# Expert layer of a transformer block: weights of the choice stored in the gathered rows, expert weights and pads loaded block by block

**Trace summary.** One profiled execution on the slowest core, in us unless ns is written; L12 is line 12 of the kernel. 1 busy time (PEld: TensorE's weight loads), 2 busy tenths in 40 slices (PEclk: granted clock), 3 DMA queues, 4 the chain that ended last, 5 costly groups with the idle time before them and its releaser, 6 DMA issues.

```text
span 1189.9 us, 24535 instructions
## 1 busy us (share of the span) xinstructions
PE 913.4 (77%) x7421; PEld 837.1 (70%) x7421; DVE 867.7 (73%) x2260; ACT 624.1 (52%) x1248; POOL 685.5 (58%) x985
## 2 busy tenths in 40 slices
PE   3388999999999999871004888999999999467563
PEld 3376888888888888761003878999989999466563
DVE  7255788888888888853022889888887887289997
ACT  1336677777777777551012666666666666222220
POOL 6322236666666667577300788888888888322223
PEclk9888999999999999985555999999999999677875
DMA  3397778899989998432397545666656663567783
GB/s 121 48 108 104 117 127 178 183 180 181 189 181 179 179 178 172 136 121 106 133 378 232 162 142 155 183 181 190 182 170 186 170 177 76 198 235 262 275 284 111
DMA packets 148658, 204.40 MB, mean 172 GB/s; under 512 B 19779, under 2 KB 125485, under 8 KB 148528
## 3 DMA queue, kind: packets, MB, share of 16 engines
q1 hardware_dynamic: 122768, 147.47, 52.1%
q0 software_dynamic: 21408, 51.18, 13.8%
q10 hardware_dynamic: 4352, 4.20, 1.0%
HBM read 96.52 MB, written 80.80 MB: 149 GB/s over the span
## 4 chain that ended last, share of the span: by engine, by line
issue 18%; POOL 12%; SPq 5%; DVE 4%; DMA 4%; PE 4%; ACT 3%; POOLq 0%; DVEq 0%; ACTq 0%
POOL yk_scratch L1111 7%; SPq L1045 3%; PE ps_gu L1344 2%; DMA xin<-xs_scratch 2%; POOL ids L1103 2%; POOL wres L1127 2%; POOL wres L1131 2%; ACT y_sb L1158 1%; DMA yk_scratch<-y_sb,ids 1%; SPq L1044 1%; DVE wres L1249 1%; ACT wres L1138 1%; DMA wres<-h_scratch 1%; DVE act L1281 1%; DVE wres L1313 1%
## 5 line engine op out<-in xcount | busy, mean ns | idle before, releaser
L1344 PE MATMUL ps_gu<-x_hi,gu_s 128*96 128x256 f32 x1272 | 288.3, 311 | 57.3 <-DVE act L1325 49.0
L1111 POOL DMA_INDIRECT yk_scratch<-y_sb,ids x254 | 269.4, 1061 | 69.6 <-issue 53.7
L1344 PEld LDWEIGHTS ps_gu<-x_hi,gu_s 128*96 128x96 f32 x1272 | 205.5, 180 | 59.9 <-issue 44.8
L303 POOL DMA_INDIRECT xs_scratch<-rows,slot_u x192 | 193.0, 1005 | 59.2 <-issue 54.6
L595 DVE TENSOR_REDUCE mx<-ps 128x2 f32<-128x512 f32 x256 | 175.0, 685 | 71.2 <-PE ps L822 68.9
L452 ACT ACTIVATE pt<-ps 128x512 f32<-128x512 f32 x256 | 153.0, 608 | 84.8 <-PE ps L836 80.2
L1344 PE MATMUL ps_gu<-x_lo,gu_s 128*96 128x256 f32 x636 | 191.9, 302 | 0.0
L834 PE MATMUL ps<-q_st,k_st 128*128 128x256 f32 x512 | 140.8, 297 | 7.5 <-ACT pt L452 6.8
L1358 PE MATMUL ps_x<-ident,xin 128*128 128x128 f32 x508 | 81.4, 284 | 78.0 <-DMA xin<-xs_scratch 64.2
L836 PE MATMUL ps<-nmx,sel 128*128 128x256 f32 x512 | 134.0, 283 | 0.0
L1344 PE MATMUL ps_y<-wd_s,a_hi 96*128 96x256 f32 x636 | 121.5, 285 | 5.9 <-DVE a_lo L1328 3.9
(11 more groups left out here) (196 smaller groups left out, 2075.9 us busy)
## 6 DMA issues: line engine op xcount, KB each, us to landing
xin<-xs_scratch SPq DMA_DIRECT2D x127, 264.0 KB
wres<-yk_scratch SPq DMA_DIRECT2D x16, 1536.0 KB, 6.9
xs_scratch<-padt SPq DMA_DIRECT2D x33, 264.0 KB, 2.5
q_st<-qk_hi SPq DMA_DIRECT2D x64, 128.0 KB
k_st<-qk_hi SPq DMA_DIRECT2D x64, 128.0 KB
q_st<-qk_lo SPq DMA_DIRECT2D x64, 128.0 KB
k_st<-qk_lo SPq DMA_DIRECT2D x64, 128.0 KB
wres<-in_wall SPq DMA_DIRECT2D x1, 5120.0 KB, 27.0
```

The lines of the kernel that those rows point to most:

```text
L303: g.indirect_dma_start(out=xs_dram, out_offset=bass.IndirectOffsetOnAxis(ap=slot_u[:, n.p, j, k:k + 1], axis=0), in_=rows[:, n.p, j, k], i ...
L1111: g.indirect_dma_start(out=yk_dram, out_offset=bass.IndirectOffsetOnAxis(ap=ids[:, c % IB, i:i + 1], axis=0), in_=y_sb[:, c % YB, i], in_o ...
L1344: ins = t.matmul(out, a, b, start=start and i == 0, stop=stop and i == len(terms) - 1)
```

**Timings so far.**

- median of 3 runs: 1190.08 us (1188.99 to 1191.96)
- the profiled execution: 1191.65 us, span 1189.9 us
- busy share of the span: PE 77%, VectorE (DVE) 73%, GpSimd (POOL) 58%, ScalarE (ACT) 52%
- attention stage: 0 to 587 us
- first transposes of a block of the expert stage: 627.03 us
- shared expert and token stage: from about 1030 us to the end
- one load of a block, one pad: 264 KB each
- GpSimd's two operations per batch in the token stage: 1.27 and 1.34 us each

**Reference program.**

```python
scores = sigmoid(x @ gate_w)                       # x: [4096, 256], 32 experts
topk_w, topk_i = top_k(scores, 6)
topk_w = topk_w / (sum(topk_w) + 1e-20)
act = silu(x @ wg[e]) * (x @ wu[e])                # 96 channels for each expert e
routed = sum over the 6 chosen e of topk_w * (act @ wd[e])
shared = silu(x @ sg) * (x @ su) @ sd
out = x1 + gb * (routed + shared)
```

**Modification.**

1. VectorE writes the normalized weight of each choice into column 257 of the row that is scattered, where the separate tile `wk_all` was written before.
2. In the expert stage VectorE takes row number and weight out of the loaded block; GpSimd took the row number alone.
3. ScalarE multiplies by the weight as it copies the result out of PSUM, now in two instructions of 128x256 where one of 128x512 was.
4. In the token stage the sum has five additions of 128x512 on VectorE and a sixth, of the results 4 and 5, on GpSimd, where VectorE had twelve multiply-adds of 128x256.
5. SyncE asks for the weights of eight experts at the start and for four more at every fourth block; pads are written one per block, three ahead. A pad's source is one row of 264 numbers in each partition, read twice.
6. The splits of the weights go by two experts up to expert 8, two such steps ahead of the blocks, and by one after that.
7. Each expert gets at least one block.

```diff
...
                     ge(pool, s["ids_put"], n.done())
+                    ge(pool, s["wk_done"], n.done())
...
                     dve.wait_ge(s["routed"], n5.done(len(ROUTED), ROUTED["kinv"]))
-                    v.tensor_tensor(wk_all[:, bass.ds(n5.n * TT, TT)], top[:, :, 0:TOPK],
+                    ge(dve, s["rows_set"], 1)
+                    ge(dve, xs_stored[n5.p], n5.pair * 16 * TT * TOPK)
+                    v.tensor_tensor(rows[:, n5.p, :, :, WKC], top[:, :, 0:TOPK],
...

-        GROUPS = ((0, 4), (4, 8), (8, 16), (16, E))
-        AHEAD = 8
-        XB, YB, IB = 4, 3, 8
+        GROUPS = [(0, 2), (2, 4)] + [(e, e + 4) for e in range(4, E, 4)]
+        SPLITS = [(e, e + 2) for e in range(0, 8, 2)] + [(e, e + 1) for e in range(8, E)]
+        XB, YB, IB, PB = 4, 3, 8, 8
...
         def _(sp):
-            for g, (e0, e1) in enumerate(GROUPS):
+            def weights(g):
+                e0, e1 = GROUPS[g]
                 sp.dma_start(wres[:, e0:e1, WCOL:2 * WCOL], wall[e0:e1].rearrange("j p c -> p j c"))\
                     .then_inc(w_loaded[g], 16)

-            def pads(e0, e1):
-
-                for e in range(e0, e1):
-                    at = sp.value_load(pad_at[0:1, e:e + 1], min_val=e * ER, max_val=e * ER + TOK)
-                    sp.dma_start(xs_dram[bass.ds(at, SB)].rearrange("(i q) c -> q i c", q=P), padt[:])\
-                        .then_inc(pads_stored[group_of(e)], 16)
+            def pad(e):
+
+                at = sp.value_load(pad_at[0:1, e:e + 1], min_val=e * ER, max_val=e * ER + TOK)
+                sp.dma_start(xs_dram[bass.ds(at, SB)].rearrange("(i q) c -> q i c", q=P),
+                             padt[:].unsqueeze(1).broadcast_to([P, TT, RW]))\
+                    .then_inc(pads_stored[e % PB], 16)

             def load(j):

                 at = sp.value_load(tab[0:1, 1, j:j + 1], min_val=0, max_val=E * EB)
-                for g, (e0, e1) in enumerate(GROUPS):
-                    if j == e0:
-                        sp.wait_ge(pads_stored[g], 16 * (e1 - e0))
+                if j < E:
+                    sp.wait_ge(pads_stored[j % PB], 16 * (j // PB + 1))
                 ge(sp, s["xT_ready"], j - XB + 1)
-                ge(sp, s["ids_done"], j - XB + 1)
+                ge(sp, s["iw_done"], j - XB + 1)
                 sp.dma_start(xin[:, j % XB], xs_dram[bass.ds(at * SB, SB)].rearrange("(i q) c -> q i c", q=P))\
                     .then_inc(x_loaded[j % XB], 16)

+            for g in range(3):
+                weights(g)
             sp.wait_ge(s["tab_ready"], 2)
-            pads(0, 8)
+            for e in range(3):
+                pad(e)
             for j in range(N):
-                if 8 + 4 * j < E:
-                    pads(8 + 4 * j, 12 + 4 * j)
+                if j + 3 < E:
+                    pad(j + 3)
                 load(j)
+                for g, (e0, e1) in enumerate(GROUPS):
+                    if e0 == j + 8:
+                        weights(g)
...

-            def take_ids(j):
-
-                pool.wait_ge(x_loaded[j % XB], 16 * (j // XB + 1))
-                g.tensor_copy(ids[:, j % IB].unsqueeze(2), xin[:, j % XB, :, IDC:IDC + 1].bitcast(U32))\
-                    .then_inc(s["ids_done"], 1)
-
             def scatter(c):

                 pool.wait_ge(s["y_done"], c + 1)
-                pool.wait_ge(s["ids_done"], c + 1)
+                pool.wait_ge(s["iw_done"], c + 1)
                 for i in range(TT):
                     g.indirect_dma_start(out=yk_dram,
-                                         out_offset=bass.IndirectOffsetOnAxis(ap=ids[:, c % IB, i:i + 1], axis=0),
+                                         out_offset=bass.IndirectOffsetOnAxis(
+                                             ap=iw[:, c % IB, i, 0:1], axis=0),
                                          in_=y_sb[:, c % YB, i], in_offset=None, bounds_check=TOK * TOPK - 1,
                                          oob_is_err=False).then_inc(y_stored[c % YB], 16)

-            take_ids(0)
-            take_ids(1)
-            for b in range(N + 2):
-                if b + 2 < N:
-                    take_ids(b + 2)
-                if b >= 2:
-                    scatter(b - 2)
-
+            for c in range(N):
+                scatter(c)
+
+            def add_pair(n):
+
+                pool.wait_ge(yk_loaded[n % 3], 48 * (n // 3 + 1))
+                ge(pool, s["t_comb"], n - 1)
+                g.tensor_tensor(pair[:, n % 2], yk[:, n % 3, :, 4 * D:5 * D], yk[:, n % 3, :, 5 * D:6 * D], ALU.add)\
+                    .then_inc(s["t_pair"], 1)
+
+            add_pair(0)
             for n in range(B):
+                if n + 1 < B:
+                    add_pair(n + 1)
                 pool.wait_ge(s["t_comb"], n + 1)
-                pool.wait_ge(yk_loaded[n % 3], 48 * (n // 3 + 1))
...
                 .then_inc(s["tab_ready"], 1)
-            for g in range(2):
-                act.wait_ge(w_loaded[g], 16)
-                split_hi(4 * g, 4)
+            def split_next(u):
+                e0, e1 = SPLITS[u]
+                act.wait_ge(w_loaded[group_of(e0)], 16)
+                split_hi(e0, e1 - e0)
+
+            for u in range(2):
+                split_next(u)
...
                 ge(act, y_stored[c % YB], 16 * TT * (c // YB))
-                a.activation(y_sb[:, c % YB], ps_y[c % 2][:], ACT.Copy).then_inc(s["y_done"], 1)
+                act.wait_ge(s["iw_done"], c + 1)
+                for i in range(TT):
+                    ins = a.activation(y_sb[:, c % YB, i], ps_y[c % 2][:, i], ACT.Copy,
+                                       scale=iw[:, c % IB, i, 1:2].bitcast(F32))
+                ins.then_inc(s["y_done"], 1)
...
                     evacuate(b - 2)
-                if AHEAD + b < E:
-                    e = AHEAD + b
-                    act.wait_ge(w_loaded[group_of(e)], 16)
-                    split_hi(e, 1)
+                if b + 2 < len(SPLITS):
+                    split_next(b + 2)
...
             dve.wait_ge(s["sched"], 3)
-            v.tensor_scalar(nb[:], nb[:], ROUND, None, ALU.subtract).then_inc(s["sched"], 1)
+            v.tensor_scalar(nb[:], nb[:], ROUND, 1.0, ALU.subtract, ALU.max).then_inc(s["sched"], 1)
...

-            for g in range(2):
-                split_lo(4 * g, 4, g + 1)
+            def split_next(u):
+                e0, e1 = SPLITS[u]
+                split_lo(e0, e1 - e0, u + 1)
+
+            def splits_of(e):
+                return [e0 <= e < e1 for e0, e1 in SPLITS].index(True) + 1
+
+            for u in range(2):
+                split_next(u)
...
                     .then_inc(s["xlo_done"], 1)
+
+            def take(j):
+
+                dve.wait_ge(x_loaded[j % XB], 16 * (j // XB + 1))
+                v.tensor_copy(iw[:, j % IB], xin[:, j % XB, :, IDC:WKC + 1].bitcast(U32)).then_inc(s["iw_done"], 1)
...
                 x_low(j)
+                take(j)
             for b in range(N):
                 if b + 2 < N:
                     e_of.append(which(b + 2))
-                    ge(dve, s["w_lo_done"], min(2 + max(b + 3 - AHEAD, 0), 2 + E - AHEAD))
+                    ge(dve, s["w_lo_done"], splits_of(min(b + 2, E - 1)))
                     gu_copy(b + 2, e_of[b + 2])
                 dve.wait_ge(s["silu_done"], b + 1)
                 v.tensor_tensor(a32[:, b % 2], ps_gu[b % 2][0:FE, 1], sg[:, b % 2], ALU.mult).then_inc(s["act_done"], 1)
                 if b + 2 < N:
                     x_low(b + 2)
+                    take(b + 2)
                 dve.wait_ge(s["ahi_done"], b + 1)
                 ge(dve, s["down_done"], b - 1)
                 v.tensor_tensor(a_lo[:, b % 2], a32[:, b % 2], a_hi[:, b % 2].bitcast(F32), ALU.subtract)\
                     .then_inc(s["alo_done"], 1)
                 v.tensor_copy(wd_s[0:FE, b % 2], expert(e_of[b])[0:FE, :, GU:WCOL]).then_inc(s["wdcp_done"], 1)
-                if AHEAD + b < E:
-                    split_lo(AHEAD + b, 1, 2 + b + 1)
-
-            dve.wait_ge(s["w_hi_done"], 2 + E - AHEAD + 2)
+                if b + 2 < len(SPLITS):
+                    split_next(b + 2)
+
+            dve.wait_ge(s["w_hi_done"], len(SPLITS) + 2)
...
                 ge(dve, s["t_gated"], n - 1)
-                for k in range(TOPK):
-                    if k:
-                        dve.wait_ge(s["t_acc"], n * (TOPK - 1) + k)
-                    for i in range(TT):
-                        ins = v.scalar_tensor_tensor(
-                            out=acc[:, n % 2, i], in0=yk[:, n % 3, i, k * D:(k + 1) * D],
-                            scalar=wk_all[:, TT * n + i, k:k + 1],
-                            in1=acc[:, n % 2, i] if k else ps_y[n % 2][:, i], op0=ALU.mult, op1=ALU.add)
-                    ins.then_inc(s["t_acc"] if k < TOPK - 1 else s["t_comb"], 1)
+                total = acc[:, n % 2]
+                terms = [yk[:, n % 3, :, k * D:(k + 1) * D] for k in range(4)] + [pair[:, n % 2]]
+                for j, term in enumerate(terms):
```

(35 more changed lines are left out.)

**After the run.** Change in run time: -4.9%.

The changed kernel takes 1132.01 us (median of 4, 1129.36 to 1136.21) against 1191.02 us before; the ratio is 0.9505, 95% interval 0.9465 to 0.9544. Its profiled execution, the fastest of the four, took 1129.36 us, span 1127.6 us, 62.3 us less than the span before; the medians differ by 59.0 us.

The account below looks back on a forecast made before the run. The prediction took transfers to bound the expert stage's start, GpSimd its middle and VectorE the token stage. Gains of 28, 10 and 20 us sum to 58 us, giving 1132 us, range 1108 to 1160.

Parts of the forecast that it names:

- Start: Start of the expert stage, bound by transfers: fewer weights and pads ahead of the first block, net gain about 28 us.
- Block 0 was forecast 25 us sooner: Expert stage: eight experts' weights and four pads ahead of block 0, not 32 and eight, bring it some 25 us sooner.
- until about block 25 the bytes bound it: Expert stage: some 33 MB at 304 to 340 GB/s last up to 685 to 697 us; before, block 25 falls near 720.
- Middle: Middle of the expert stage, paced by GpSimd: without its 0.3 us copy, 0.1 us less for 100 blocks, 10 us.
- Its first reason: Middle of the expert stage: a longer issue gap on GpSimd limits the gain to 0.1 us per block.
- the second: Middle of the expert stage: PE, 95% busy just behind GpSimd, limits the gain to 0.1 us per block.
- Token stage: Token stage, bound by VectorE: sum falls from 5.35 to 3.4 us; net 1.25 us for 16 batches, 20 us.
- a collision with GpSimd's third operation: Token stage: a_lo's 1.07 us read as colliding with GpSimd's two operations; a third gives 0.7 us back.
- The strongest way to the other side: Five token-stage sums stretch by 0.65 us, costing 22 us; early blocks take over 5 us; about 1205 us; slower 0.04.
- The wait added in the attention stage: Attention stage: one small added wait that should already be met, with no term in the sum.

**Why the total was right, and which terms weren't.**

The forecast was 1132 us and the time is 1132.01; the sum was 58 us in three terms: 28 at the start of the expert stage, 10 in its middle, 20 in the token stage. They measured 24.7, 19.0 and 15.9 us, and 2.7 us came between the last two. All three signs hold, and the start is the largest as forecast. That the total fits to a tenth of a per cent is luck: the terms missed by -3.3, +9.0 and -4.1 us, another 2.7 us was in no term, and the 62.3 us of the traces shrink to 59.0 in the medians, since the profiled execution of the changed kernel is the fastest of its four.

The main cause of the outcome is the order of SyncE's work at the start of the expert stage. With weights and pads put back in their old orders, and all else as changed, the kernel takes 1165.31 us, so that this part is worth 33.3 of the 59 us. ScalarE's first silu of the expert stage comes at 613.3 us and not at 641.4. (ScalarE computes one silu per block, so its start marks the block.)

**Start, 28 us forecast, 24.7 measured: right size, mechanism only half right.** Block 0 was forecast 25 us sooner; its first transposes come at 602.6 us for 627.0. For this the forecast weighed bytes: 10.5 MB of weights and eight pads ahead of block 0, and then 33 MB at 304 to 340 GB/s as the bound up to block 25. The bytes ahead of block 0 count: with the weights' order alone put back the kernel takes 1148.51 us, and the first load of a block is issued at 619.2 us for 599.6. But the pads count for more, and mostly not by bytes. With their order alone put back the kernel takes 1156.06 us. Each takes about 1.2 us of SyncE, twelve stood ahead of the first load (four more than the forecast counted), and four ahead of each of the next ones, which were thus issued about 5.7 us apart. PE can't begin the products of block 0 before block 2 is loaded, so this held the first block as well. The kernel before shows the same, four pads in 3.77 us between two loads that stand 5.7 us apart; the second view, of its transfers from 624 to 640 us, has twelve pads landing 2.2 us after their issue, so that no queue of bytes stands behind them:

```profile
591.51 31.21 SPq L1045 DMA_DIRECT2D xs_scratch<-padt  x12
623.51 0.41 SPq L1056 DMA_DIRECT2D xin<-xs_scratch  x1
624.70 3.77 SPq L1045 DMA_DIRECT2D xs_scratch<-padt  x4
629.25 0.40 SPq L1056 DMA_DIRECT2D xin<-xs_scratch  x1
```

```profile
xs_scratch<-padt SPq DMA_DIRECT2D x12, 264.0 KB, 2.2
```

The step "until about block 25 the bytes bound it" is wrong. Block 26 comes at 709 us, not at 685 to 697, and in the kernel before at 734 us, not near 720; both marks were too early by similar amounts, which is why their difference fits. With part of the traffic gone from there (all weights asked for first, DMA engines 67% busy and not 81%) a block still took 3.62 us for 3.70. These blocks are held by the chain through ScalarE and VectorE that splits an expert's weights (`wres` below, `y_sb` is the evacuation, ScalarE's copy of the result out of PSUM). The chains of waits, before (657 to 725 us) and after (635 to 705 us):

```profile
by line: issue 21.7%; DVE wres L1249 18.8%; ACT wres L1138 17.1%; ACT y_sb L1158 15.1%; DVE act L1281 12.3%; DVE gu_s L1261 4.9%; PE ps_gu L1344 3.3%; DVEq L1256 2.2%; ACTq L54 1.2%; DVEq L1261 0.9%; PE ps_x L1358 0.9%; DVE x_lo L1266 0.9%;
```

```profile
by line: issue 22.0%; DVE wres L1265 15.4%; PE ps_gu L1374 12.3%; ACT wres L1148 11.8%; DVE act L1310 11.3%; ACT y_sb L1174 9.5%; DVE x_lo L1289 5.2%; PE ps_x L1388 5.1%; DVE gu_s L1284 4.9%; DVEq L1279 1.0%; ACT a_hi L1190 0.8%; ACTq L54 0
```

Where the splits end, so does the slow pace: blocks 24 and 25 have a split only after the change, and took 3.6 us each for 2.5 before. The forecast left out what the change put on this chain: ScalarE's evacuation with the weight takes two instructions of 0.46 us where one of 0.58 was. With one instruction put back, which leaves the weight out, blocks 5 to 26 took 3.9 us less. Two more blocks have a split in them (28 steps, two ahead of the blocks, against 24 in the blocks before), which makes the 2.2 us of blocks 24 and 25. Together the change gave back 7.7 us of the 32.5 that the orders brought up to block 26. The 2.3 us of these that lie ahead of block 5 aren't assigned: the new source of the pads and the splits by two experts weren't tried alone, and the stage's first load is issued 0.2 to 2.0 us later in the seven traces with the change than in the one before.

**Middle, 10 us forecast, 19.0 measured: the mechanism was right, the term mis-sized.** GpSimd set the pace; with the copy of row number and weight put back on it a block takes 2.78 us, against 2.57, and the whole 1149.32 us. The forecast took off only 0.1 us for a copy of 0.3 us, for a longer issue gap and because PE was 95% busy. Its first reason holds, and comes out of the rows: the copy's 0.30 us went, the gap that had stood behind it grew from 0.16 to 0.305 us, and the two scatters became 0.03 us shorter each (1010 to 983 ns), 0.20 us in all where 0.21 was measured. Of the second it made too much: 95% reads as 0.14 us of room in a block of 2.76 us, and 0.19 came out. The 2.57 us of now are PE's time for a block without a pause, so the gain could hardly have been larger; they are also what two scatters with their gaps take, so GpSimd is as full as PE. Part of the 19.0 us may be scatter: in five other traces with this code in blocks 26 to 126 the gain is 14 to 17 us, still more than the 10 forecast.

**Token stage, 20 us forecast, 15.9 measured: right size, wrong payer.** The sum on VectorE fell by 1.71 us per batch (forecast 1.95), and 1.06 came out. The forecast gave 0.7 us back to a collision with GpSimd's third operation. With that operation moved to VectorE, a batch takes 8.28 us for 7.96 and the kernel 1139.25 us, so it pays. What takes the gain back is the input of the shared expert: VectorE's wait for it grew by 8.6 us over the stage, with the DMA engines 87% busy for 77% before, and in a run that left out two more additions (and with them part of the result), 0.60 of 1.43 us came out and the engines stood at 92%. How much of the wait is lack of bandwidth, and how much that SyncE asks for this input behind 1.5 MB of results, wasn't tried.

The collision itself is in the traces: two a_lo take 2.24 us when GpSimd's two operations fall on them and 0.76 us for two when GpSimd is idle. VectorE and GpSimd in the kernel before, the first line early in the stage with GpSimd idle:

```profile
1038.58 0.76 DVE L1328 TENSOR_TENSOR a_lo<-act,a_hi 96x256 fp32r<-96x256 f32 x2 [0.15 <-ACT a_hi L1206]
...
1095.97 2.24 DVE L1328 TENSOR_TENSOR a_lo<-act,a_hi 96x256 fp32r<-96x256 f32 x2 [0.15 <-ACT a_hi L1206]
```

```profile
1095.24 1.27 POOL L1127 TENSOR_TENSOR wres<-wres 128x512 f32<-128x512 f32 x1 [6.40 <-DVE wres L1313]
1096.59 1.34 POOL L1131 TENSOR_TENSOR wres<-wres 128x512 f32<-128x512 f32 x1
```

But the change left it as it was, 1067 ns and 1068 ns in the mean: in the changed kernel the third operation (1088.30 to 1089.77 us in one batch) falls where VectorE waits for the shared expert's input (1088.6 to 1089.65). In 13 of the 16 batches no addition runs beside the third operation, and the additions take 692 ns; in the other three, single ones take up to 1.65 us. That VectorE's wait made it nearly free is read off this coincidence and not isolated by a run.

**The other side.** The strongest way to the other side had the five sums stretched by 0.65 us each, and early blocks at over 5 us: the additions took 0.74 us, the early blocks 3.7 us. The wait added in the attention stage was forecast to cost nothing: the expert stage begins at 588.04 us and at 586.99 before, and at 587.2 to 588.9 in the other traces with the change, so it cost 2 us at most, and one trace of before can't show whether it cost any.

**What to carry to other kernels.**

Where one queue issues loads, stores and constants, cost it by its number of issues as well as by bytes, and put ahead of the first load only what the first block needs: here four small writes between two loads held every early block to the queue's pace. A copy of 0.3 us that stands on the engine that sets the pace is worth taking off even if the next engine is 95% busy; but count the gap that opens where it stood (here 0.15 us) and the next engine's own time per block, where the gain ends at the latest. A factor folded into an evacuation may double its instructions; look for the stretches in which that engine is on the chain, not at its busy share over the whole.

**What the runs showed of the hardware.**

- SyncE's issue of a pad whose address is read from a register takes about 1.2 us in a row of twelve (14.2 us). The Trainium skill ("DMA: Bandwidth & Descriptors", section "Issuing engines are not separate DMA queues") calls the sequencer's time to start a DMA usually small relative to the DMA itself. Here it isn't small: 1.2 us stand against 2.2 us from the issue of such a pad to its landing, and with the pads' order alone put back the kernel took 24.1 us more.
- A vector operation with both inputs in SBUF (a_lo) takes 0.41 us alone and 0.81 to 1.5 us when a GpSimd operation on SBUF runs; the multiplication just before it, which reads PSUM, takes 0.41 us in either case. The Trainium skill ("SBUF — State Buffer", section "SBUF: two separate sides") says that a VectorE operation with two SBUF inputs and a GpSimd operation that reads SBUF exclude each other for the whole instruction. The 2.24 us for two a_lo beside 1.27 and 1.34 us on GpSimd agree with that: the second ends 0.3 us after GpSimd's second operation.
- The issue of a scatter on GpSimd leaves a gap of 0.30 us behind another scatter and of 0.16 us behind a small copy, so that taking off a copy of 0.30 us freed only half of it.
